# Self-attention: softmax sums inverted as rows and spread over the heads by fp32r products; row maxima turned by fp32r products

### Which function is being tuned?

```python
def _attention(x, ctx, wq, wk, wv, wo, bo):      # self-attention: ctx is x
    q = (x @ wq).reshape(B, N, HEADS, DHEAD).transpose(0, 2, 1, 3)
    k = (ctx @ wk).reshape(B, M, HEADS, DHEAD).transpose(0, 2, 1, 3)
    v = (ctx @ wv).reshape(B, M, HEADS, DHEAD).transpose(0, 2, 1, 3)
    sim = jnp.einsum('bhid,bhjd->bhij', q, k) * SCALE
    attn = jax.nn.softmax(sim, axis=-1)
    out = jnp.einsum('bhij,bhjd->bhid', attn, v)
    out = out.transpose(0, 2, 1, 3).reshape(B, N, INNER)
    return out @ wo + bo
```

### What was edited?

The sums stay rows: `invert` takes the reciprocal of the whole `sums` tile (128 x 512) in place and splits it into a high and a low fp32r part. `spread_inverse` becomes two fp32r products of 512 columns with a selector `pick` (128 x 128) that ScalarE writes for each pair, in the `fill` of the same `k` that uses it. `turn_sum_rows` is gone. `turn_max` uses fp32r products with an fp32r identity. Some tiles move so that the new ones find room.

```diff
+            def pick_pair(b, p):                    # ScalarE
+                n = PAIRS * b + p
...
+                if n >= 2:
+                    act.wait_ge(rinv_tr.handle, n - 1)
+                nc.scalar.activation(pick[:, n % 2, :].rearrange("p (h m) -> p h m", h=2),
+                                     ident_r[:, p:p + D1 + 1:D1].bitcast(F32).unsqueeze(2).broadcast_to([P, 2, D1]), ACT.Copy)\
+                    .then_inc(pick_ready.up(), 1)
             def fill(b, k):                         # ScalarE
...
+                if element(b - 1) and k in (3, 4):
+                    for p in ((7, 8) if k == 3 else (9,)):
+                        pick_pair(b - 1, p)
+                if element(b) and 15 <= k <= 18:
+                    for p in range(max(0, 2 * (k - 16)), min(2 * (k - 15), EARLY)):
+                        pick_pair(b, p)
+                if element(b) and k == 19:
+                    pick_pair(b, EARLY - 1)
...
-            def invert(b, late, one):               # VectorE
-                need_at(sum_tr, 2 * b + late + 1)
-                lo, hi = (EARLY, PAIRS) if late else (0, EARLY)
-                turned = one.rearrange("p (i h n) -> p i h n", i=RT, h=2)
-                for half in range(2):
-                    last = nc.vector.reciprocal(rnat[:, :, half, lo:hi], turned[:, :, half, lo:hi])
-                last.then_inc(rnat_ready.up(), 1)
+            def invert(b, late, k):
+                n = 2 * b + late
+                if k == 0:
+                    need_at(sum_added, PAIRS * b + (PAIRS if late else EARLY))
+                    nc.vector.reciprocal(sums[:, :], sums[:, :]).then_inc(inv_step.up(), 1)
+                if k == 1:
+                    need_at(inv_step, 2 * n + 1)
+                    nc.vector.tensor_copy(inv_hi[:, :], sums[:, :]).then_inc(inv_step.up(), 1)
+                    need_at(inv_step, 2 * n + 2)
+                    nc.vector.tensor_tensor(inv_lo[:, :], sums[:, :], inv_hi[:, :].bitcast(F32), ALU.subtract)\
+                        .then_inc(inv_ready.up(), 1)
...
                 if before and k == 1:
-                    invert(b - 1, 1, bank[2])
+                    invert(b - 1, 1, 0)
+                if before and k == 1:
+                    invert(b - 1, 1, 1)
...
                 if element(b) and k == 15:
-                    invert(b, 0, bank[2])
+                    invert(b, 0, 0)
+                    invert(b, 0, 1)
...
             def turn_max(g):                        # TensorE
...
-                    last = nc.tensor.transpose(bank[7][0:D1 + 1, i * P:(i + 1) * P], nmax[:, g % 2, i, :], ident[:, :])
+                    last = mm(bank[7][0:D1 + 2, i * P:(i + 1) * P], nmax[:, g % 2, i, :], ident_r[:, :],
+                              start=True, stop=True)
...
-            def turn_sum_rows(b, late, one):
-                need_at(sum_added, PAIRS * b + (PAIRS if late else EARLY))
-                for i in range(RT):
-                    last = nc.tensor.transpose(one[:, i * P:(i + 1) * P], sums[:, i * P:(i + 1) * P], ident[:, :])
-                last.then_inc(sum_tr.up(), 1)
             def spread_inverse(b, p, one):
-                need_at(rnat_ready, 2 * b + (1 if p < EARLY else 2))
-                for i in range(RT):
-                    for h, half in enumerate(halves):
-                        last = mm(one[half, i * P:(i + 1) * P], rnat[:, i, h, p:p + 1].broadcast_to([P, D1]),
-                                  ident[:, :], start=True, stop=True)
-                last.then_inc(rinv_tr.up(), 1)
+                need_at(inv_ready, 2 * b + (1 if p < EARLY else 2))
+                n = PAIRS * b + p
+                need_at(pick_ready, n + 1)
+                mm(one, pick[:, n % 2, :], inv_hi[:, :], start=True, stop=False)
+                mm(one, pick[:, n % 2, :], inv_lo[:, :], start=False, stop=True).then_inc(rinv_tr.up(), 1)
```

More of the change, by code:

```diff
@@ L82, in build @@
         ones = sb("ones", [P, P])
-        vip_mask = sb("vip_mask", [P, 2, H, NIP])
         minus_half = sb("minus_half", [P, RT * H])
@@ L103, in build @@
         w2q = split_weight("w2q", INNER)
+        with ExitStack() as norm_time:
+            nrows = norm_time.enter_context(nc.sbuf_tensor("nrows", [P, 2, 2 * P], F32))
+            cols = norm_time.enter_context(nc.sbuf_tensor("cols", [P, 2, P], F32))
+            vip_mask = norm_time.enter_context(nc.sbuf_tensor("vip_mask", [P, 2, H, NIP], F32))
+            vipT = norm_time.enter_context(nc.sbuf_tensor("vipT", [P, 2, LANE + H * NIP], F32))
+        inv_hi = sb("inv_hi", [P, BANK], F32R)
+        inv_lo = sb("inv_lo", [P, BANK], F32R)
+        pick = sb("pick", [P, 2, P], F32R)
         w0_room = sb("w0_room", [P, 4, ET, C])
@@ L119, in build @@
         n_tail = sb("n_tail", [P, 2, BANK], F32R)
-        nrows = sb("nrows", [P, 2, 2 * P])
-        cols = sb("cols", [P, 2, P])
         stats = sb("stats", [P, RT, 6])
@@ L134, in build @@
         attnT = sb("attnT", [P, PAIRS, BANK])
-        nmax = sb("nmax", [P, 2, RT, D1 + 1])
+        nmax = sb("nmax", [P, 2, RT, D1 + 2], F32R)
+        ident_r = sb("ident_r", [P, P], F32R)
         mrow = sb("mrow", [P, BANK], F32R)
@@ L139, in build @@
         one_col = sb("one_col", [P, P - 1])
-        rnat = sb("rnat", [P, RT, 2, PAIRS])
         sums = sb("sums", [P, BANK])
         gram = sb("gram", [P, NT])
-        vipT = sb("vipT", [P, 2, LANE + H * NIP])
         ip_n2 = sb("ip_n2", [P, B * NIP])
@@ L329, in build @@
         at_evac = sig("at_evac")
-        sum_tr = sig("sum_tr")
-        rnat_ready = sig("rnat_ready")
+        pick_ready = sig("pick_ready")
+        inv_step = sig("inv_step")
+        inv_ready = sig("inv_ready")
         rinv_tr = sig("rinv_tr")
@@ L813, in exps @@
                     .then_inc(exp_done.up(), 1)
+            def pick_pair(b, p):
+                n = PAIRS * b + p
+                if n == 0:
+                    act.wait_ge(ones_ready, 1)
+                if n >= 2:
[3 more added lines that the diff above has]
+                    .then_inc(pick_ready.up(), 1)
             def fill(b, k):
@@ L900, in _ @@
             last.then_inc(cleared, 1)
-            nc.vector.memset(nmax[:, :, :, :], 0.0)
+            nc.vector.memset(nmax[:, :, :, :].bitcast(F32), 0.0)
             nc.vector.memset(gain[:, :, :], 1.0)
@@ L1214, in first_slot @@
                         nc.vector.memset(mrow[:, :].bitcast(F32), 0.0)
+                        nc.vector.tensor_copy(ident_r[:, :], ident[:, :])
                         nc.vector.memset(ones_r[:, :].bitcast(F32), 1.0).then_inc(ones_ready, 1)
@@ L1261, in add_sums @@
                 need_at(sum_mm, g + 1)
-                if g % PAIRS == 0:
-                    nc.vector.tensor_copy(sums[:, :], bank[7]).then_inc(sum_added.up(), 1)
+                if g % PAIRS in (0, EARLY):
+                    if g:
+                        need_at(inv_ready, 2 * (g // PAIRS) + (g % PAIRS == EARLY))
+                    nc.vector.tensor_scalar(sums[:, :], bank[7], 1e-30, None, ALU.add).then_inc(sum_added.up(), 1)
                 else:
@@ L1929, in fill @@
                 if before and k == 1:
-                    turn_sum_rows(b - 1, 1, bank[2])
                     project_heads(b - 1, 0, 2, bank[3])
@@ L1956, in fill @@
                     value_part(b + 1, 0, k - 13, bank[3])
-                if element(b) and k == 15:
-                    turn_sum_rows(b, 0, bank[2])
                 if element(b + 1) and k == 15:
@@ L1987, in emptied @@
                 if before and k == 1:
-                    need_at(rnat_ready, 2 * b)
                     need_at(o_added, 2 * RT * (b - 1) + 3)
@@ L2007, in emptied @@
                     need_at(v_evac, 12 * b + 12)
-                if element(b) and k == 15:
-                    need_at(rnat_ready, 2 * b + 1)
                 if element(b + 1) and 13 <= k <= 15:
```

### Where does the old version spend its time?

How to read it: one execution, slowest core, us unless ns; L and a number is a source line. 1 busy time by engine, 2 the same in 40 slices (tenths; PEclk the granted TensorE clock), 3 DMA queues, 4 the chain that set the end, 5 groups by cost and what they waited for, 6 DMA issues and landing times.

```text
span 1284.9 us, 19043 instructions
## 1 busy us (share of the span) xinstructions
PE 1207.0 (94%) x7508; PEld 749.8 (58%) x7508; DVE 795.8 (62%) x1543; ACT 495.9 (39%) x723; POOL 486.0 (38%) x282
## 2 busy tenths in 40 slices
PE   6799898998999999999999999999997999999898
PEld 5344344435555666556665566655665676767677
DVE  5344555667686656755567555676316878778584
ACT  2344544343444333443333433344314434343211
POOL 3220817131854444444444545445602333222100
PEclk9575878669999999999999999999999899999899
DMA  5010101000000000000000000002000000000000
GB/s 133 1 42 1 42 1 44 9 0 1 1 1 1 1 1 1 1 21 1 1 1 1 4 19 1 1 1 77 7 24 10 13 11 1 1 1 1 1 11 31
DMA packets 17718, 16.68 MB, mean 13 GB/s; under 512 B 4427, under 2 KB 15071, under 8 KB 17631
## 3 DMA queue, kind: packets, MB, share of 16 engines
q1 hardware_dynamic: 15200, 13.84, 3.9%
q10 hardware_dynamic: 2431, 1.63, 0.5%
HBM read 14.15 MB, written 1.31 MB: 12 GB/s over the span
## 4 chain that ended last, share of the span: by engine, by line
PE 83%; DVE 10%; issue 4%; ACT 2%; DMA 0%; POOL 0%; SPq 0%; POOLq 0%; DVEq 0%; ACTq 0%
PE scores L1875 10%; PE scores L1835 8%; PE scores L1513 6%; PE scores L1471 5%; PE scores L1817 4%; PE scores L2055 4%; PE scores L1908 3%; PE scores L1839 3%; PE scores L1900 3%; PE scores L1472 3%; PE scores L1473 3%; PE scores L1474 3%; PE scores L2133 3%; PE scores L2121 3%; PE scores L1886 3%
## 5 line engine op out<-in xcount | busy, mean ns | idle before, releaser
L1239 DVE TENSOR_REDUCE nmax<-scores 128x2 f32<-128x1024 f32 x160 | 195.2, 1220 | 55.7 <-PE scores L1817 55.5
L812 ACT ACTIVATE prob<-scores 128x1024 f32<-128x1024 f32 x108 | 105.6, 1026 | 168.9 <-PE scores L1839 168.9
L653 ACT ACTIVATE attnT<-scores 13x512 f32<-13x512 f32 (+2 forms) x142 | 83.7, 589 | 209.3 <-PE scores L1875 91.8
L601 POOL TENSOR_TENSOR ksum<-prob 128x1024 f32<-128x1024 f32 x27 | 64.9, 2403 | 244.0 <-PE scores L1886 198.1
L625 POOL TENSOR_TENSOR prob<-prob,inv 128x616 f32<-128x616 f32 x40 | 50.7, 1269 | 194.4 <-DVE inv L1388 194.4
L1875 PE MATMUL scores<-prob,vals 128*64 128x512 f32 x432 | 104.0, 601 | 0.0
L812 ACT ACTIVATE probT<-scores 128x1024 f32<-128x1024 f32 x52 | 50.9, 1026 | 83.5 <-PE scores L1839 83.5
L1817 PE MATMUL scores<-k_hi,q_hi 64*128 64x512 f32 x320 | 72.3, 446 | 2.2 <-DVE nmax L1239 1.2
L1835 PE MATMUL scores<-q_hi,k_hi 64*128 64x512 f32 x320 | 64.8, 398 | 7.2 <-issue 6.4
L1002 DVE TENSOR_TENSOR probT<-scores,prob 73x512 f32<-73x512 f32 x60 | 41.0, 683 | 48.3 <-PE scores L1513 36.4
L1839 PE MATMUL scores<-mrow,ones_r 64*128 64x512 f32 x320 | 64.8, 397 | 3.0 <-DVE mrow L1245 3.0
(11 more groups left out here) (321 smaller groups left out, 2738.5 us busy)
## 6 DMA issues: line engine op xcount, KB each, us to landing
resid<-x ACTq DMA_DIRECT2D x4, 320.0 KB, 7.3
w2v<-L_xattn_a_wv SPq DMA_DIRECT2D x1, 1280.0 KB, 6.7
w2k<-L_xattn_a_wk SPq DMA_DIRECT2D x1, 1280.0 KB, 5.4
out<-attnT SPq DMA_DIRECT2D x4, 320.0 KB, 2.5
wo<-L_xattn_a_wo SPq DMA_DIRECT2D x1, 800.0 KB, 4.9
w2o<-L_xattn_a_wo SPq DMA_DIRECT2D x1, 800.0 KB, 7.0
w_room<-L_xattn_a_wq SPq DMA_DIRECT2D x2, 320.0 KB, 3.1
w_room<-L_xattn_a_wq SPq DMA_DIRECT2D x8, 80.0 KB, 2.9
```

Source lines behind the costliest of these rows:

```text
L601: nc.gpsimd.tensor_tensor(total, a[:, 0:2 * BANK], a[:, 2 * BANK:4 * BANK], ALU.add)\
L653: nc.scalar.activation(out, in_, ACT.Copy, scale=scale).then_inc(done.up(), 1)
L812: nc.scalar.activation(ring[(2 * g + c // 2) % 3][:, half:half + 2 * BANK], two, ACT.Exp)\
L1239: nc.vector.tensor_reduce(nmax[:, g % 2, i, 0:D1 + 1:D1], scores[:, 0:2, :], X, ALU.max, negate=True)\
```

### How long did it take before?

| what | value |
|---|---|
| time, median of 3 runs | 1286.71 us (1286.1 to 1287.83) |
| profiled execution, its span | 1286.62 us, 1284.9 us |
| TensorE (PE) busy | 1207.0 us, 94% of the span; 128.78 of 132.00 us from 646 to 778 us |
| VectorE (DVE), ScalarE (ACT) busy | 795.8 us (62%), 495.9 us (39%) |
| chain that ended last | PE 83%, DVE 10% |
| granted TensorE clock, 410 to 910 us | 1.00 |
| PE waits from 410 to 940 us, all rows of the view | 5.0 + 1.3 + 0.9 + 0.7 us |
| ScalarE copy of 128x512, exponential of 128x1024, mean | 598 ns, 1026 ns |
| VectorE reciprocal 128x16, mean | 250 ns |
| four turns of the row maxima (L1847), start to the next product | 423.99 to 424.58 us |
| fp32r products of 256 columns (L1788 to L1791) | start at 560.00, 560.12, 560.24, 560.35 us |
| VectorE cast of the maxima, mean, and `max_rows`' product that waits for it | 685 ns; L1839 at 425.62 us |

### What did the forecast say?

The prediction took TensorE, busy 97% of the time, as the self-attention loop's bound. 22 us saved against 32 lost (13 reciprocal, 19 selectors) made 10 us slower, less a little for uncertainty: 1295 us, range 1283 to 1306.

### What happened to the run time?

Run time went up by 1.6%.

| | time, us | ratio to the kernel before |
|---|---|---|
| before | 1287.03 (1286.1 to 1287.83) | |
| after | 1308.7 (1304.25 to 1310.47) | 1.0163 [1.0137, 1.019] |

The account below looks back on a forecast made before the run.

Parts of the forecast that it names:

- The direction: Whole kernel: 10 us slower, less a little for uncertainty; slower by over 0.2% given 0.70, within 0.2% 0.13, faster 0.17.
- the two main mechanisms: Self-attention loop: TensorE loses 13 us to VectorE's whole-tile reciprocal and 19 us to selectors ScalarE writes late.
- The gain: TensorE products in the self-attention loop: cheaper spread, turned sums and turned maxima together save about 22 us.
- The spread's price: Two pairs' spread on TensorE: four fp32r products take about 1.0 us, not 1.80; 15.6 us saved for 40 pairs.
- The turned maxima: Row maxima turned by fp32r products on TensorE: 0.1 us saved a group, 4 us in all; from 4 lost to 10 gained.
- The selectors: At k = 16, 17, 18, 3 and 4, TensorE waits about 1.05 us some 18 times: 19 us lost.
- The reciprocal: VectorE's inversion of 512 elements takes about 3.4 us, its split 1.1 more; TensorE loses 13 us waiting.
- the late cast of the maxima at k = 15: VectorE's cast comes about 2 us late behind the inversion; TensorE loses 2 us at each k = 15.
- The wait at k = 1: TensorE stands about 1 us at k = 1 for VectorE's late cast of the maxima.
- The clock: TensorE's clock behind waits: the prediction has no term for a fall and charges only the time TensorE stands.
- The range: Time of the whole changed kernel: from 1283 to 1306 us, around a predicted 1295 us.
- The strongest way to the other side: Whole kernel: selectors come in time, only the reciprocals cost, 1277 us; no own chance, faster by over 0.2% given 0.17.

### Why was the prediction wrong in size?

**The main cause.** The change put two kinds of wait into a loop that TensorE bounds, each of them worth about what the cheaper products save: for the selectors (the small operand of the new spread, which ScalarE writes for each pair), and behind the long inversion of the sums on VectorE. Times in us, by what was taken out of the changed kernel; the two copies of the sums leave out the reciprocal and the remainder:

| | full inversion | inversion cut to two copies |
|---|---|---|
| selector written just before its use | 1308.7 | 1284.13 |
| selector half a turn earlier | 1284.26 | 1262.48 |

The late selectors cost 24.4 us with the full inversion (1308.7 less 1284.26) and 21.7 with the short one. The long inversion cost 24.6 and 21.8 us. The products gain 24.2 us (1286.67 of the kernel before, measured beside it, less 1262.48). 24.2 less 24.6 less 21.7 is the loss of 22 us. The 2.8 us between the two readings of each cost lie within the spread of the changed kernel (1304.25 to 1310.47 us). Either cost alone would have eaten the gain, to within 3 us; together they make the kernel 1.6% slower.

**The direction and the two main mechanisms were right.** The prediction forecast a loss, from a reciprocal of the whole tile on VectorE ahead of the row maxima's cast, and from selectors that ScalarE writes only behind its copy of the keys or queries. Both stand in the trace of the kernel after, as forecast: the reciprocal takes 3.34 us (3.4 expected) and the cast comes 2.15 us late (about 2 expected); TensorE waits for a selector 18 times, 18.9 us in all (some 18 times and 19 us expected).

**The gain was put at 22 us and is 24.2, partly by luck.** The spread's price was right: two pairs take 1.02 us where the selectors come in time (about 1.0 expected, 1.80 before), 1.10 behind a wait. The turned maxima were put at 4 us, by the price of an fp32r product of 256 columns, and four of them take 0.39 us in place of 0.58: 7.6 us for 40 groups. That is nearly twice the term, and part of it is lost again. A wait for which the trace shows no releaser grew from 6.4 to 8.1 us, and turned alone in the kernel before, the maxima brought only 3.3 us (1287.09 to 1283.75): in two turns a stretch at half clock took back 2.6 us.

**The selectors were put at 19 us and cost 21.7 to 24.4.** The waits add up to 18.9 us, but the wait is not the whole loss. From the last product of the keys to the first of the spread 1.36 us pass (430.63 to 431.99) where back-to-back products are 0.23 apart, and the second product of the spread starts 0.31 behind the first in place of 0.23: 1.2 us a time, 22 us for 18.

**The reciprocal was put at 13 us and cost 22 to 25: this is the step that failed.** The 13 us were 2 us for the late cast of the maxima at k = 15 in each of four elements, about 1 at k = 1 of the next, and 1.5 at the end. Measured from the maxima of one pair to those of the next, with the selectors late in both kernels, the full inversion makes the four turns from k = 15 longer than the short one does by 14.6 us in all (8 charged), and the three from k = 1 by 8.2 (3 charged). At k = 15 the waits are 2.15 us three times and 3.13 once. Two things were missing from the term.
- The wait at k = 1 is not the one that the prediction charged, for a late cast of the maxima. The addition of a finished block to the residual stands behind the inversion on VectorE, and in the program TensorE may not write the scores into that bank before it is done. It waited 1.5, 1.5 and 2.9 us, 5.9 in all; in the last case both the cast of the high part (0.90 us, 0.43 elsewhere) and the subtraction for the low part (1.62 us, 0.69 elsewhere) were slower beside work on GpSimd.
- The clock. The prediction charged a wait as the time that TensorE stands still. But the granted clock, 1.00 through most of the loop before, fell to half behind four of the inversion's waits (near 594, 761, 815 and 925 us); with the inversion cut short, none of those four is there. What such a stretch costs can be read from the same turn of the first two elements: from the maxima of pair p = 8 to those of p = 9, the full inversion adds 2.43 us where the clock held (19.11 against 16.68 us) and 3.88 where it fell (20.54 against 16.66), 1.45 us more. Four such stretches are some 5 to 6 us (an estimate from these turns), a term that the prediction put at nothing.

The range ended at 1306 us; the time is 1308.7. The strongest way to the other side, selectors in time and only the inversion's cost, was put at 1277 us. Run as such, with each selector half a turn earlier, the changed kernel took 1284.26, 7 us more than that, since the inversion then cost 21.8 us and not 13, against products that gave 24.2 and not 22.

**What stays open.** Why the clock falls behind one wait and not behind another of the same length: in the first and the second element of the kernel after, the waits for the cast of the maxima are both 2.15 us, and the clock fell behind the second alone. With the selectors half a turn earlier it held behind a wait of 3.13 us at 905 us. The number of such stretches probably differs between executions too: the four of the changed kernel took 1304.25 to 1310.47 us at mean granted clocks from 0.933 to 0.924, and the trace shows one of the four. Two more stretches, at 310 and 713 us in the kernel after, lie behind waits that the kernel before has (0.83 and 1.6 us there, 1.0 and 1.8 after) without a fall. They also appear with the maxima turned alone; the one near 710 us is missing with the short inversion and the early selectors, though the 1.8 us wait is there, so the products by themselves do not settle it.

### What carries over to other kernels?

Where TensorE bounds a loop, price a change by what each product waits for in its new place and not by the product alone: a helper operand that another engine writes "in the same step" stands behind that engine's older work of the step, and here a selector written half a step earlier was worth 24 us with no other edit. An operation put into another engine's queue delays everything behind it in that queue, so list all that TensorE takes from there (here the maxima and a bank that had to be emptied), and keep reciprocals on small tiles: a few columns per row cost 0.5 us here, the whole tile 3.3. Charge a wait of some 2 us with more than its length, for the products behind it may run at the lower clock.

### What did the runs show of the hardware?

- VectorE's reciprocal of 128x512 takes 3344 ns, a multiplication of the same tile 417 ns (median), an eighth. The Trainium skill (VectorE: DVE Perf Modes, "First, the fixed hardware budget") says that the reciprocal is an iterative divide with a repeat count of 8. The ratio to the multiplication fits, but against a one-element reduction of the same tile (677 ns) it is 4.9, so no run here shows that the count sets the time.
- A short cast on VectorE between tiles in SBUF can last as long as an operation beside it on GpSimd: 0.43 us in one place, 2.48 us in another, beside an addition of 2.50 us. A reduction of one element that makes the same copy took 674 to 687 ns in every place.
- Four fp32r products of 128 columns took 0.39 us to the next product, four fp32 transposes of the same tiles 0.58.
- The granted clock of TensorE fell to half behind single waits of 1.0 to 3.1 us in a loop that is otherwise almost full, but not behind every one of them: it held behind one of 3.13 us.
